# Row weights in PSUM, one strided sum over the gathered rows, and one bank for the dense heads' sums

## What was changed

The weights of the gathered rows move from SBUF to a PSUM bank, to which VectorE writes them and from which it reads them for the product. The 16 weighted rows are added by one reduction over a strided view in place of three halvings and a last addition. The bank for the weights is one of the two that held the dense heads' sums; all dense heads now share the other, so TensorE's first matmul of a head waits until the head before is taken, and ScalarE takes a head's sum at the start of the next head's first step instead of behind its second.

```diff
-        wts = sb("wts", [128, 2, GH, TOP])
...
-        MARK, DS, SIDE, OUT = (0, 1), (2, 3), (4, 5), (6, 7)
+        MARK, DS, SIDE, OUT = (0, 1), (2, 3), (4, 5), 6
+        wts = bank[7][:, 0:2 * GH * TOP].rearrange("p (s h j) -> p s h j", s=2, h=GH)
...
             dve.tensor_tensor(prod, got[:, hd], grow(wts[:, side, hd, :], 2, 128), ALU.mult).then_inc(slot_free, 1)
             dve.wait_ge(slot_free, GH + GH * t + hd + 1)
-            for i, k in enumerate((8, 4, 2)):
-                dve.tensor_tensor(prod[:, 0:k], prod[:, 0:k], prod[:, k:2 * k], ALU.add).then_inc(halved, 1)
-                dve.wait_ge(halved, 3 * (GH * t + hd) + i + 1)
-            dve.tensor_tensor(kv[:, hd, :], prod[:, 0], prod[:, 1], ALU.add).then_inc(summed, 1)
+            dve.tensor_reduce(kv[:, hd, :], prod.rearrange("p j c -> p c j"), AX.X, ALU.add).then_inc(summed, 1)
             dve.wait_ge(summed, GH * t + hd + 1)
...
         def weighted(pe, t, n):
             d, b = divmod(n, BATCHES)
             wait_for(m, pe, wt_made, STEPS * t + n + 1)
-            if b == 0 and (d >= 2 or not first_tile(t)):
-                wait_for(m, pe, dense_taken, DENSE * t + d - 1)
-            o = bank[OUT[d % 2]][:, 0:128]
+            if b == 0 and (d >= 1 or not first_tile(t)):
+                wait_for(m, pe, dense_taken, DENSE * t + d)
+            o = bank[OUT][:, 0:128]
...
-            act.activation(kv[:, GH + d, :], bank[OUT[d % 2]][:, 0:128], ACT.Copy, scale=inv_z[:, d:d + 1]).then_inc(dense_taken, 1)
+            act.activation(kv[:, GH + d, :], bank[OUT][:, 0:128], ACT.Copy, scale=inv_z[:, d:d + 1]).then_inc(dense_taken, 1)
...
             for n in range(STEPS):
+                if n == 0 and attend:
+                    take_dense(act, t - 1, DENSE - 1)
+                if n in (BATCHES, 2 * BATCHES, 3 * BATCHES):
+                    take_dense(act, t, n // BATCHES - 1)
                 exp_scores(act, t, n)
...
                 if n == 1 and attend:
                     copy_xq(act, t - 1)
-                    take_dense(act, t - 1, DENSE - 1)
-                if n in (BATCHES + 1, 2 * BATCHES + 1, 3 * BATCHES + 1):
-                    take_dense(act, t, n // BATCHES - 1)
```

More of the change, by code:

```diff
@@ L1494, in memory_attention @@
         w_shifted, w_exped, posted = sem("w_shifted"), sem("w_exped"), sem("rows_posted")
-        slot_free, halved, summed = sem("slot_free"), sem("rows_halved"), sem("summed")
+        slot_free, summed = sem("slot_free"), sem("summed")
         gathered = [sem(f"gathered{i}") for i in range(GH)]
```

## The computation

```python
scores, idx = jax.lax.top_k(sim, PK_TOPK)                 # 16 of 64 keys, twice
...
final_scores, pk_idx = jax.lax.top_k(score, FINAL_TOPK)   # 16 of the 256 pairs
final_scores = jax.nn.softmax(final_scores, axis=-1)
...
k = jnp.einsum('bnhk,bnhkd->bnhd', kv_scores, keys_table[ind])
v = jnp.einsum('bnhk,bnhkd->bnhd', kv_scores, values_table[ind])
...   # causal attention over the 65 tokens of an image
return out @ Wo
```

## Where the time went without the edit

| | before |
|---|---|
| median of 3 runs | 3058.71 us |
| profiled execution, its time | 3055.75 us |
| its span | 3053.9 us |
| PE / DVE / ACT / POOL busy, share of the span | 88% / 58% / 42% / 39% |
| stretch 2202 to 2291 us, 89 us: PE / DVE / ACT / POOL busy | 84.88 / 71.36 / 53.91 / 69.34 us |
| gathers in that stretch | 65 |
| granted TensorE clock in that stretch | 1.00 |
| chain that ended last: POOL / PE / DVE / issue | 23% / 10% / 8% / 8% |

### Its profile

The page is one execution under the profiler, slowest core; times in us unless marked ns, Lnnn a source line. Parts: engine busy times, 40 slices in busy tenths (PEclk is TensorE's granted clock), DMA queues, the critical chain, the costliest instruction groups (busy, mean ns, idle before and its releaser), DMA issues. The chain is left out here.

```text
span 3053.9 us, 65133 instructions
## 1 busy us (share of the span) xinstructions
PE 2676.9 (88%) x23275; PEld 2051.1 (67%) x23275; DVE 1770.8 (58%) x5237; ACT 1273.6 (42%) x2245; POOL 1197.6 (39%) x1069
## 2 busy tenths in 40 slices
PE   5999999998999999666628999999999989999994
PEld 3666666666666744532217888888888888888884
DVE  1243234324432433556687888778878787888742
ACT  0142223222322333124315655555665555566562
POOL 2010001000100000000057777777777777777774
PEclk9999979997999799557758999999999999999996
DMA  2100010001000000000141111111121111112111
GB/s 80 63 1 0 0 64 1 0 0 64 1 0 0 2 0 0 5 2 1 48 133 50 45 49 49 48 49 49 49 51 48 50 48 48 49 49 51 48 49 38
DMA packets 45580, 105.63 MB, mean 35 GB/s; under 512 B 22963, under 2 KB 23283, under 8 KB 44595
## 3 DMA queue, kind: packets, MB, share of 16 engines
q0 software_dynamic: 33792, 69.27, 8.9%
q1 hardware_dynamic: 11510, 32.37, 3.1%
HBM read 101.04 MB, written 0.53 MB: 33 GB/s over the span
## 5 line engine op out<-in xcount | busy, mean ns | idle before, releaser
L2045 POOL DMA_INDIRECT me_got<-in_table,me_rows x1024 | 1111.4, 1085 | 319.4 <-issue 311.5
L1734 PE MATMUL me_bank<-me_tab,me_wt 128*128 128x128 f32 x4096 | 581.6, 286 | 21.9 <-ACT me_wt L1746 20.1
L1734 PEld LDWEIGHTS me_bank<-me_tab,me_wt 128*128 128x128 f32 x4096 | 505.9, 194 | 61.0 <-issue 46.2
L1720 PEld LDWEIGHTS me_bank<-me_split,me_spread 128*128 128x128 bf16 x6144 | 392.9, 99 | 83.7 <-issue 17.2
L1720 PE MATMUL me_bank<-me_split,me_spread 128*128 128x128 bf16 x6144 | 435.1, 221 | 12.6 <-DVE me_split L1691 12.6
L1746 ACT ACTIVATE me_wt<-me_bank 128x512 f32<-128x512 f32 x512 | 305.4, 597 | 312.0 <-PE me_bank L1725 309.0
L1740 ACT ACTIVATE me_penalty<-me_bank,me_threshold 128x512 bf16<-128x512 f32 x512 | 351.8, 687 | 169.1 <-PE me_bank L1710 162.8
L357 POOL TENSOR_SCALAR mixw<-mixw,const 128x4608 f32<-128x4608 f32 x4 | 47.7, 11925 | 718.9 <-DMA mixw<-in_mixw 718.9
L759 DVE TENSOR_SCALAR relu<-bank 128x512 f32<-128x512 f32 x128 | 88.6, 692 | 406.6 <-PE bank L536 406.6
L536 PE MATMUL bank<-zt,const 96*128 96x512 f32 x512 | 261.9, 603 | 11.4 <-DVE mixed L719 8.1
L556 PEld LDWEIGHTS bank<-const,relu 128*128 128x128 f32 x1536 | 201.0, 191 | 92.4 <-issue 92.4
(11 more groups left out here) (317 smaller groups left out, 3847.9 us busy)
## 6 DMA issues: line engine op xcount, KB each, us to landing
mixw<-in_mixw SPq DMA_DIRECT2D x4, 4608.0 KB, 13.8
me_got<-in_table,me_rows POOLq DMA_INDIRECT x1024
me_got<-in_spread SPq DMA_DIRECT2D x1, 2048.0 KB, 7.4
const<-in_const SPq DMA_DIRECT2D x1, 658.5 KB
xin<-in_xin SPq DMA_DIRECT2D x1, 536.0 KB
me_got<-in_table,me_rows_cls POOLq DMA_INDIRECT x32
out_h<-h SPq DMA_DIRECT2D x1, 512.0 KB, 4.4
tok_const<-in_tok_const SPq DMA_DIRECT2D x1, 194.0 KB, 2.3
```

What stands on the lines that cost most here:

```text
L1720: pe.matmul(bank[DS[n % 2]][:, 128 * i:128 * i + 128], spread[:, 4 * (n % BATCHES) + i, :], split[k][:, tokens(n)], start=(i == 0 and k == ...
L1734: ins = pe.matmul(o, wt[:, n % 2, 128 * i:128 * i + 128], tab[:, d, 4 * b + i, :], start=(b == 0 and i == 0), stop=(b == BATCHES - 1 and i ...
L2045: pool.indirect_dma_start(got[:, hd, j, :], None, io["table"], bass.IndirectOffsetOnAxis(rows[:, side, hd, j:j + 1], 0)).then_inc(gathered ...
```

## On the chip

The kernel now needs 0.57% less time.

The changed kernel takes 3035.66 us (median of 6 runs, 3024.68 to 3044.57), the kernel before 3056.38 us beside it: a ratio of 0.9943, 95% interval 0.9924 to 0.9962, or about 17 us faster by the ratio; the two medians lie 20.7 us apart. The forecast was 3016 us, 42 us faster.

The account below looks back on a forecast made before the run. GpSimd's gathers set the tile at about 89 us; with GpSimd down to some 83.7 us, TensorE would set it at about 86.2 us. Some 2.8 us in 15 tiles makes 42 us: 3016 us, range 2988 to 3050.

Parts of the forecast that it names:

- the product's weights in PSUM free the gathers: VectorE's product of rows and weights: with one SBUF operand it no longer delays gathers; GpSimd's tile falls from 89 to 83.7 us.
- blockade by the 512-byte columns: Strided sum blocks gathers for its whole 3.59 us, adding 5 us a tile to GpSimd: 3120 us; chance of slower overall 0.08.
- the step that put the longer sums into VectorE's slack: VectorE's strided sums cost 0.8 us more a head, 3.3 us a tile, inside the 8 us it waits for the last rows.
- the step that made TensorE the next limit: Last stage's tile: once the gathers shorten, TensorE sets it at about 86.2 us, a gain of some 2.8 us a tile.
- The single bank for the dense heads' sums: Costs TensorE little, since ScalarE empties the bank in 0.36 us while TensorE runs the next step's matmuls.

## Afterwards

### Why the prediction was right about the gathers and wrong about what sets the tile next

The change made the kernel 0.57% faster (ratio 0.9943, interval 0.9924 to 0.9962), 17 us, where 42 us had been forecast, 3016 us against a measured 3035.66 us.

**Right: the product's weights in PSUM free the gathers.** The forecast was that a product with one operand in PSUM no longer holds up GpSimd, and that this is worth 5.6 us a tile, which makes 90 us in 16 tiles. A gather that fell into the product took 2.62 us before and 0.94 us after, and all 1024 gathers together went from 1111.4 to 1026.5 us, 84.9 us less. Busy time and issue gaps together make (1026.5 + 307.2) / 16 = 83.4 us a tile for GpSimd, against 83.7 forecast. With the strided sum alone and the weights left in SBUF, the gathers took 1107.4 us and the kernel 3054.0 us, ratio 0.9998: the strided sum alone gave no gain. That the figure came out so close is in part luck: the forecast gave all of it to the product, but with the weights in PSUM and the halvings put back the gathers took 1061.2 us, 50.2 us less, because gathers then ran into the halvings, 1.37 us beside one of them; the other 34.7 us came with the strided sum. The Trainium skill ("SBUF — State Buffer", section "Who interferes with whom") says that a VectorE instruction with two SBUF inputs contends with a GpSimd instruction that reads SBUF, and that one with at most one SBUF input, outside the 2-port modes, does not. The traces here agree, 2.62 against 0.94 us.

**Right: the strided sum does not block gathers.** The forecast had named a blockade by the 512-byte columns as the strongest way to a loss (they are the columns that the sum steps through). Gathers inside the 3.68 us sum take 0.94 us. The 3120 us given for that way did not follow from its own term either: 5 us a tile in 15 tiles are 75 us, some 3134 us. The Trainium skill ("SBUF — State Buffer", section "Who interferes with whom") states that `tensor_reduce` never contends on trn2; the trace agrees, 0.94 us.

**Wrong: the step that put the longer sums into VectorE's slack.** The forecast found 8 us in a tile in which VectorE waits for the last rows, and laid the 3.3 us of longer sums into them. The slack was real, 8.06 us in the tile read, but it lay ahead of the fourth product. The sums of heads 0 and 1 come before it: they stand ahead of VectorE's split for the next tile, for which TensorE waits, and TensorE's step 18 of 32 starts, through ScalarE's exponentials, the VectorE work that ends in those sums. In this loop each strided sum adds 0.93 us (3.72 us in the changed kernel's chain against 2.41 us of halvings, 0.29 us of the last addition and short gaps), 1.9 us a tile: from head 0's product to the end of the split VectorE took 12.9 us, against 10.9 us with the halvings. With the halvings put back and the weights left in PSUM the kernel took 3015.4 us, ratio 0.9889 (0.9847 to 0.9931), 20 us under the changed kernel. Part of these 20 us may be TensorE's clock: 26.0 us of the lead arose in the first seven tiles, at a granted clock of 0.99 against 0.97, and only 2.7 us in the next seven, at 0.97 in both. How much belongs to the sums and how much to the clock no run shows. That this kernel's tile came to 86.2 us on average, the figure forecast for the changed kernel, is chance: it is 85.1 us in the first seven tiles and 87.4 us in the next seven.

**Wrong: the step that made TensorE the next limit.** The forecast let TensorE set the tile, at 86.2 us, as soon as the gathers gave way. (The figure is not the sum of the terms named for it: 84.9 us busy and a gap of 2 to 3 us make 87 to 88 us, which would have been a gain of 1 to 2 us a tile, 15 to 30 us.) TensorE's waits for VectorE and ScalarE, which the forecast counted as hanging on the gathers, hung on the loop. In the changed kernel TensorE waited 26.0 us for VectorE's split and 22.3 us for ScalarE's exponentials, and GpSimd 65.1 us for VectorE's product to free a slot. With the split's two steps each moved ahead of one of those sums the two waits of TensorE fell to 0.7 us each, the tile fell to 84.8 us and the kernel took 2980.48 us, ratio 0.9771 (0.9736 to 0.9805).

**The main cause of the measured outcome.** GpSimd was the limit, at 89.4 us a tile from its first gather to its last, and its gathers got 84.9 us shorter; 63.0 us of that turned into idle time, mostly waiting for slots (65.1 us, against 7.6 us before), because the tile is now set by the loop TensorE, ScalarE, VectorE, TensorE, which the strided sum lengthened by 1.9 us. Counted by VectorE's products the tile stayed as it was, 87.8 us before and 88.3 us after, and GpSimd's tile could fall no lower than that loop allowed, to 88.0 us. What was won, 84.9 - 63.0 = 21.9 us in the profiled executions, came at the end: before, GpSimd had fallen behind, and the last products waited 16.0 and 15.6 us for their rows; after, they waited 0.3 us. That the loop was not the limit before is shown too: with the split moved ahead in the same way in the kernel before, the time stayed (3055.56 us, ratio 1.0008, 0.9993 to 1.0024), and its chain of waits ran on the gathers throughout.

**The single bank for the dense heads' sums.** The forecast took its cost for little. It was not run alone, so its cost in time is not shown. That it is small can be argued: ScalarE takes a head's sum ahead of an exponential, so a late one would hold up TensorE there, and with the split moved ahead TensorE waited for these exponentials only 0.7 us in the whole stage.

### What to carry to other kernels

When an engine that sets the pace is relieved, look for the next limit among the loops between engines, not only among the engines' busy times: follow one handover around from tile to tile and ask which instructions stand on it. An engine's slack is of use only where it lies; 0.9 us more in front of a handover lengthened the loop while the same engine waited elsewhere. And a gain may show only at the end: compare the tile's period and the last tile apart, and take the period on the engine that sets the end. Before a shorter loop gets the whole credit, compare the granted clock of the two stretches as well.

### What the runs showed of the hardware

The additions in halves, with both inputs in SBUF, hold up gathers too, if less than the product did (2.62 us): in the kernel with weights in PSUM and the halvings back, a gather beside them took 1.37 us, against 0.94 us beside the strided sum, and all gathers 1061.2 us against 1026.5 us. Moving the product's weights to PSUM did not change the product itself, 2288 ns before and 2281 ns after; the Trainium skill ("VectorE: DVE Perf Modes", section "The perf-mode tier table (the rule you actually need)") gives an fp32 `tensor_tensor` 1x with SBUF and with PSUM operands, and the trace agrees.
